# The first stage of a two-stage transformer kernel in groups of four batches instead of pairs

### What does this kernel compute?

```python
mod = (_silu(c) @ wmod).reshape(16, 6, 1, 128)
sa, ca, ga, sb, cb, gb = (mod[:, i] for i in range(6))
ga = (2 * (ga >= 0) - 1) * maximum(abs(ga), 0.25)      # gb likewise
h = _layernorm(x) * (1 + ca) + sa
x = x + ga * attn(h)        # softmax(causal((h Wq)(h Wk)^T) / sqrt(128)) (h Wv) Wo
h = _layernorm(x) * (1 + cb) + sb
x = x + gb * ffn(h)         # six layers: local attention, then gelu feed-forward, each with token shift
```

### Which lines change?

The first stage is rewritten. It works on four groups of four batches (eight tiles), with two groups in flight that use different PSUM banks (`E_BANKS`, `O_BANKS`). Means, squares, sums of squares and scalings run once for eight tiles. Centring, residual and the second modulation move to GpSimd. The first modulation is applied by channel when the transposed tiles are copied out of PSUM. Wq Wk^T and Wv Wo are multiplied once ahead of the stage, so that each batch has one projection for the scores and one for the values, and no output projection. The softmax is divided by its sum together with the gate, behind the attention, and not on the probabilities. The modulation rows are computed for all 16 batches at once; those that are needed in every partition go through DRAM and come back as broadcasts. The weight products of layers 0 and 1 are made in the third step of the stage's loop, those of the other layers behind it. The stream's frames are the same. Cut to its core, the diff is:

```diff
+            sp.wait_ge(gate_done, 1)
+            sp.dma_start(mod_dram[:, :], rows[:].rearrange("b k d -> b (k d)")).then_inc(rows_out, 16)
+            sp.wait_ge(rows_out, 16)
+
+            def spread(dst, k, done):
+                sp.dma_start(dst, mod_dram[:, k * D:(k + 1) * D].rearrange("(o b) d -> o b d", o=1).to_broadcast([P, B, D])).then_inc(done, 16)
+
+            spread(gate1, 0, gate1_in)
+            load_x(2)
+            spread(scale2, 2, scale2_in)
+            spread(shift2, 1, shift2_in)
+            load_x(3)
...
+            def s_centre(k, g):
+                tiles, _ = group(g)
+                pool.wait_ge(s_mean[k], g + 1)
+                nc.gpsimd.tensor_tensor(x[:, tiles, :], x1[:, tiles, :], nmean[k][:, :, None].to_broadcast([P, GT, D]), ALU.add).then_inc(s_cen[k], 1)
+
...
+            def s_residual(g):
+                tiles, _ = group(g)
+                pool.wait_ge(s_gated, GT * (g + 1))
+                nc.gpsimd.tensor_tensor(x1[:, tiles, :], x1[:, tiles, :], x[:, tiles, :], ALU.add).then_inc(s_xn, 1)
...
+            def s_modulate(g):
+                tiles, _ = group(g)
+                both = x[:, tiles, :].rearrange("p (b t) d -> p b t d", t=TPB)
+                scale, shift = (buf[:, g * GB:(g + 1) * GB, None, :].to_broadcast([P, GB, TPB, D]) for buf in (scale2, shift2))
+                if g == 0:
+                    pool.wait_ge(scale2_in, 16)
+                    pool.wait_ge(shift2_in, 16)
+                pool.wait_ge(s_norm[1], g + 1)
+                nc.gpsimd.tensor_tensor(both, both, scale, ALU.mult).then_inc(s_scaled, 1)
+                pool.wait_ge(s_scaled, g + 1)
+                nc.gpsimd.tensor_tensor(both, both, shift, ALU.add).then_inc(x_full, 1)
+
...
+            def s_gain(L):
+                if L == 0:
+                    pool.wait_ge(prep_in, 16 * N_PREP)
+                if L > 1:
+                    pool.wait_ge(w1c_mm, L - 1)
+                nc.gpsimd.tensor_tensor(w1g[L % 2], w1_all[:, L], lng[:, L:L + 1].to_broadcast([P, 2 * F]), ALU.mult).then_inc(w1g_done, 1)
+
+            s_centre(0, 0)
+            s_inverse(0, 0)
+            s_centre(0, 1)
+            s_inverse(0, 1)
+            for g in range(GROUPS):
+                s_residual(g)
+                s_centre(1, g)
+                if g + 2 < GROUPS:
+                    s_centre(0, g + 2)
+                s_inverse(1, g)
+                if g + 2 < GROUPS:
+                    s_inverse(0, g + 2)
+                s_modulate(g)
+                if g == 1:
+                    pool.wait_ge(rest_in, 16 * N_REST)
+                    new_tables(0)
+                    s_gain(0)
+                    s_gain(1)
+                if g == 2:
+                    s_gain(2)
+            s_gain(3)
+            s_gain(4)
+            s_gain(5)
...
+            pool.wait_ge(s_pT, B)
+            nc.gpsimd.memset(kT[:, :, 0:WIN], 0.0).then_inc(zeroed, 1)
+            pool.wait_ge(w1c_mm, DEPTH)
+            pool.wait_ge(bias_mm, DEPTH)
+            nc.gpsimd.memset(vw[:, 0, 0, :], 0.0).then_inc(zeroed, 1)
+            for L in range(1, DEPTH):
                 new_tables(L)
...
+            def s_squares(k, g):
+                tiles, _ = group(g)
+                act.wait_ge(s_cen[k], g + 1)
...
+                nc.scalar.activation(squares[:], x[:, tiles, :], ACT.Square, scale=RMS_SCALE).then_inc(s_sq[k], 1)
...
+            for g in range(GROUPS):
+                if g + 1 < GROUPS:
+                    s_exps(g + 1)
+                s_squares(1, g)
+                if g + 2 < GROUPS:
+                    s_squares(0, g + 2)
+                if g == GROUPS - 2:
+                    s_weights(0)
+                if g + 1 < GROUPS:
+                    s_p_copy(g + 1)
+                if g + 2 < GROUPS:
+                    s_key_copy(g + 2)
+                if g == GROUPS - 2:
+                    s_weights(1)
+            for L in range(2, DEPTH):
+                s_weights(L)
...
+            def s_mean_of(k, g):
+                tiles, _ = group(g)
+                if k:
+                    dve.wait_ge(s_xn, g + 1)
+                else:
+                    dve.wait_ge(x_in[g], 16)
+                nc.vector.tensor_reduce(tsum[k][:], x1[:, tiles, :], AX.X, ALU.add).then_inc(s_sum[k], 1)
+                dve.wait_ge(s_sum[k], g + 1)
+                dve.wait_ge(s_cen[k], g)
+                nc.vector.tensor_scalar(nmean[k][:], tsum[k][:], -1.0 / D, None, ALU.mult).then_inc(s_mean[k], 1)
+
+            def s_square_sum(k, g):
+                dve.wait_ge(s_sq[k], g + 1)
+                dve.wait_ge(s_var[k], g)
+                nc.vector.tensor_reduce(ssq[k][:], squares[:], AX.X, ALU.add).then_inc(s_ssq[k], 1)
+
+            def s_normed(k, g):
+                tiles, _ = group(g)
+                dve.wait_ge(s_rstd[k], g + 1)
+                nc.vector.tensor_tensor(x[:, tiles, :], x[:, tiles, :], rstd[k][:, :, None].to_broadcast([P, GT, D]), ALU.mult).then_inc(s_norm[k], 1)
+
+            def s_h_copy(g):
+                _, banks = group(g)
+                for i in range(GB):
+                    dve.wait_ge(s_hT, 2 * g + i // 2 + 1)
+                    b = g * GB + i
+                    nc.vector.tensor_scalar(h1T[g % 2][:, i], banks[2 + i // 2][:, i % 2 * S:(i % 2 + 1) * S], modT[:, 1, b:b + 1], modT[:, 0, b:b + 1],
+                                            ALU.mult, ALU.add).then_inc(s_hTc, 1)
+
...
+            def s_gate(g):
+                _, banks = group(g)
+                if g == 0:
+                    dve.wait_ge(gate1_in, 16)
+                dve.wait_ge(s_inv, g + 1)
+                for i in range(GB):
+                    dve.wait_ge(s_att, 2 * g + i // 2 + 1)
+                    for t in range(TPB):
+                        at = t * GB + i
+                        nc.vector.scalar_tensor_tensor(out=x[:, g * GT + i * TPB + t, :], in0=banks[i // 2][:, (i % 2 * TPB + t) * D:(i % 2 * TPB + t + 1) * D],
+                                                       scalar=rin1[:, g % 2, at:at + 1], in1=gate1[:, g * GB + i, :],
...
+            s_v_copy(0)
+            s_square_sum(0, 1)
+            s_maxima(0)
+            s_normed(0, 1)
+            s_h_copy(1)
+            s_inverses(0)
+            s_v_copy(1)
+            for g in range(GROUPS):
+                s_gate(g)
+                if g + 1 < GROUPS:
+                    s_maxima(g + 1)
+                if g + 2 < GROUPS:
+                    s_mean_of(0, g + 2)
+                s_mean_of(1, g)
+                s_square_sum(1, g)
+                if g + 2 < GROUPS:
+                    s_square_sum(0, g + 2)
+                if g + 1 < GROUPS:
+                    s_inverses(g + 1)
+                if g + 2 < GROUPS:
+                    s_normed(0, g + 2)
+                    s_h_copy(g + 2)
+                    s_v_copy(g + 2)
+                s_normed(1, g)
...
+            def s_project(g):
+                _, banks = group(g)
+                if g > 1:
+                    pe.wait_ge(s_gated, GT * (g - 1))
+                if g == 1:
+                    pe.wait_ge(fold_done, 1)
+                for i in range(2):
+                    pe.wait_ge(s_hTc, GB * g + 2 * i + 2)
+                    mm(banks[i], fold_qk, h1T[g % 2][:, 2 * i:2 * i + 2, :].rearrange("p b t -> p (b t)"), start=True, stop=True).then_inc(s_aT, 1)
+                pe.wait_ge(s_hTc, GB * g + GB)
+                for i in range(2):
+                    for t in range(4):
+                        last = mm(banks[2 + i][:, t * D:(t + 1) * D], h1T[g % 2][:, 2 * i + t // 2, t % 2 * P:(t % 2 + 1) * P], fold_vo, start=True, stop=True)
+                    last.then_inc(s_v, 1)
+
...
+            def s_weights(L):
+                if L == 0:
+                    pe.wait_ge(s_pTc, (GROUPS - 1) * GB)
+                    pe.wait_ge(s_gated, (GROUPS - 1) * GT)
+                    pe.wait_ge(prep_in, 16 * N_PREP)
+                    pe.wait_ge(rest_in, 16 * N_REST)
+                pe.wait_ge(w1g_done, L + 1)
+                if L:
+                    pe.wait_ge(w1c_done, L)
+                for i in range(2):
+                    last = mm(E_BANKS[2 + i][:, 0:F], center[:], w1g[L % 2][:, i * F:(i + 1) * F], start=True, stop=True)
+                last.then_inc(w1c_mm, 1)
+                if L:
+                    pe.wait_ge(bias_done, L)
+                for i in range(2):
+                    mm(E_BANKS[i][0:1, 0:F], lnb[:, L:L + 1], w1_all[:, L, i * F:(i + 1) * F], start=True, stop=False)
+                    last = mm(E_BANKS[i][0:1, 0:F], ident[0:DEPTH, L:L + 1], b1_all[:, i * F:(i + 1) * F], start=False, stop=True)
+                last.then_inc(bias_mm, 1)
+
+            s_turn(0)
+            s_project(0)
+            s_scores(0)
+            s_turn(1)
+            s_p_turn(0)
+            s_project(1)
+            for g in range(GROUPS):
+                s_outputs(g)
+                if g + 1 < GROUPS:
+                    s_scores(g + 1)
```

(169 more changed lines are left out.)

286 lines of the change are left out of this document (87 added, 199 removed).

### Where does the old version spend its time?

The page is one execution under the profiler, slowest core; times in us unless marked ns, Lnnn a source line. Parts: engine busy times, 40 slices in busy tenths (PEclk is TensorE's granted clock), DMA queues, the critical chain, the costliest instruction groups (busy, mean ns, idle before and its releaser), DMA issues. The chain is left out here.

```text
span 3464.4 us, 162598 instructions
## 1 busy us (share of the span) xinstructions
PE 3295.8 (95%) x64545; PEld 2420.1 (70%) x64545; DVE 2657.1 (77%) x3954; ACT 2427.6 (70%) x4543; POOL 2461.7 (71%) x2109
## 2 busy tenths in 40 slices
PE   4557999999999999999999999999999999999996
PEld 3444777777777777777777777777777777777775
DVE  5656877877878778778778778778778778777784
ACT  3334777777777777777777777777777777777774
POOL 1216777777777777777777777777777777777773
PEclk9778999999999999999999999999999999999998
DMA  3002222223222223222223222223222223222221
GB/s 98 13 5 63 60 65 58 57 66 93 56 64 62 56 61 99 56 58 68 56 58 99 60 58 63 61 58 94 65 58 58 66 58 88 66 61 56 62 64 49
DMA packets 148071, 217.66 MB, mean 63 GB/s; under 512 B 31013, under 2 KB 48563, under 8 KB 148025
## 3 DMA queue, kind: packets, MB, share of 16 engines
q1 hardware_dynamic: 148026, 217.08, 23.4%
HBM read 24.01 MB, written 4.21 MB: 8 GB/s over the span
## 5 line engine op out<-in xcount | busy, mean ns | idle before, releaser
L424 POOL TENSOR_TENSOR rsum<-rsum,rn 128x1024 f32<-128x1024 f32 x384 | 726.8, 1903 | 416.2 <-DVE rn L834 416.1
L416 POOL TENSOR_TENSOR rsum<-prod 128x512 f32<-128x512 f32 x768 | 971.5, 1276 | 40.6 <-DVE prod L811 29.2
L811 DVE TENSOR_TENSOR prod<-gp,tables 128x1024 f32<-128x1024 f32 x768 | 920.0, 1218 | 33.2 <-ACT sq L556 21.8
L1036 PE MATMUL gp<-wqkv,yT 128*128 128x512 f32 x1536 | 799.5, 603 | 2.1 <-DVE prod L811 1.4
L556 ACT ACTIVATE sq<-gp 128x512 f32<-128x512 f32 x768 | 459.8, 599 | 171.0 <-PE gp L1036 146.4
L430 POOL TENSOR_TENSOR pr<-pr,pinv 128x1024 f32<-128x1024 f32 x192 | 365.3, 1903 | 211.1 <-DVE pinv L857 211.1
L564 ACT ACTIVATE qT<-tp 128x512 f32<-128x512 f32 x384 | 229.3, 597 | 394.4 <-PE tp L1046 394.2
L1046 PEld LDWEIGHTS tp<-ident,rsum 128*128 128x128 f32 x3072 | 369.0, 142 | 162.9 <-ACT qT L564 64.7
L1046 PE MATMUL tp<-ident,rsum 128*128 128x128 f32 x3072 | 469.2, 275 | 4.2 <-POOL rsum L424 2.4
L818 DVE TENSOR_REDUCE n<-sq 128x16 f32<-128x1024 f32 x384 | 457.4, 1212 | 11.0 <-ACT sq L556 0.4
L1091 PEld LDWEIGHTS zp<-wo,oT 128*128 128x128 f32 x3072 | 375.4, 193 | 92.9 <-issue 92.3
(11 more groups left out here) (241 smaller groups left out, 5058.8 us busy)
## 6 DMA issues: line engine op xcount, KB each, us to landing
vw<-v SPq DMA_DIRECT2D x1152, 128.0 KB, 2.3
vw<-v SPq DMA_DIRECT2D x576, 64.0 KB, 2.1
wqkv<-in_L_ffn_Wqkv SPq DMA_DIRECT2D x24, 256.0 KB, 4.0
wqkv<-in_L_ffn_Wqkv SPq DMA_DIRECT2D x6, 512.0 KB, 4.4
wo<-in_L_ffn_Wo SPq DMA_DIRECT2D x24, 128.0 KB, 2.9
x<-in_L_attn_x SPq DMA_DIRECT2D x4, 512.0 KB, 8.8
out<-x SPq DMA_DIRECT2D x4, 512.0 KB, 4.4
x<-in_L_ffn_W SPq DMA_DIRECT2D x1, 2046.0 KB
```

Of the source, the lines that this page charges most:

```text
L416: nc.gpsimd.tensor_tensor(rsum[:, c].rearrange("p (h x d) -> p h x d", x=2, d=DH // 2), straight, crossed[:, :, ::-1, :], ALU.add).then_in ...
L424: nc.gpsimd.tensor_tensor(both, both, rn[:, 2 * i * HPC:(2 * i + 2) * HPC, None].to_broadcast([P, 2 * HPC, DH]), ALU.mult).then_inc(rot_do ...
L811: nc.vector.tensor_tensor(prod[:, c % 2].rearrange("p (w h d) -> p w h d", w=2, d=DH), G[c % 2][:, None, :].to_broadcast([P, 2, CH]).rearr ...
L1036: last = mm(G[c % 2], yT[:, s, 0:P], wqkv[:, CHUNK_COL[c]:CHUNK_COL[c] + CH], start=True, stop=True)
```

### How long did it take before?

| | |
|---|---|
| median of three runs | 3467.43 us (3461.94 to 3469.16) |
| the profiled execution's own time | 3466.16 us |
| its span | 3464.4 us |
| TensorE busy | 3295.8 us (95%) |
| VectorE busy | 2657.1 us (77%) |
| GpSimd busy | 2461.7 us (71%) |
| ScalarE busy | 2427.6 us (70%) |

### What happened to the run time?

Faster: a run takes 2.7% less time than it did.

| | before | changed |
|---|---|---|
| median | 3466.85 us (4 runs, 3461.94 to 3469.16) | 3371.27 us (4 runs, 3367.30 to 3373.01) |
| span of the profiled execution | 3464.4 us | 3365.5 us |
| the stage's first operation on VectorE (before: a copy for the first modulation; changed: the first sum of a mean) | 17.63 us | 13.79 us |
| last tile of `x` written | 262.33 us | 145.57 us |
| stream's first copy | 269.65 us | 171.73 us |

The kernel became faster: the ratio is 0.9725, with a 95% interval of 0.9708 to 0.9741, or 95.6 us. The stream's first copy comes 97.9 us earlier and the span ends 98.9 us earlier, so the gain comes from ahead of the stream.

A forecast was written before the change was run, and what follows sets the result against it. TensorE bounds the stream, a chain of short dependent steps the first stage. Head to about 50 us, last tile about 130, about 25 more: stream starts near 156 instead of 269.65, 114 us earlier, giving 3354 us, range 3334 to 3378.

The forecast's parts named there:

- The stage lies ahead of the stream: First stage, wholly before the untouched stream: the end moves by what the stream's first copy moves, 114 us earlier.
- The head, until the first group's gate: Start of the first stage, with the modulation ahead of the first mean and two groups filled: lasts until about 50 us.
- VectorE has some 63 us of work, GpSimd about 48: First stage, four groups: total work of these two engines by the wide durations, neither being the limit.
- A step, from one group's gate to the next one's: First stage, gate through copies: 22 to 25 us while the next group is fed, 13 to 18 in the last two.
- The weight products and tables behind the last tile: Between last tile and stream: last layers' gain and bias products and ten rotary tables add about 25 us.
- The way to slower: First stage: DRAM broadcasts and weights queued behind them delay the stream past 277 us, time 3475 us; slower 0.02.

### Why the time fell by 96 us and not by 113

The forecast was 3354 us, 113 us below the kernel before; 3371.3 us were measured.

**The main cause of the outcome: more batches share each trip through the engines' hand-offs.** The changed operations were also run with fewer batches in work at once. With two batches at once the stream's first copy came at 270.3 us, no earlier than in the kernel before (269.7). With one group of four at a time it came at 205.3 us, with two groups of two in flight at 197.9, and with the change's two groups of four at 171.7. (The times were 3475.3, 3403.0, 3402.4 and 3371.3 us.) A step's cost for two batches was 30.6 us before. With the change's operations it was 28.5 us for two batches alone, 20.6 (half of 41.2) for four alone, 17.1 for two groups of two in flight, and 14.0 (half of 28.05) for two groups of four. A trip is a row of dependent operations on five engines: when the batches of a lone group doubled, it lengthened from 28.5 to 41.2 us. TensorE's clock explains a small part of this at most: in the middle of the run with two batches alone TensorE was busy for about 11.5 us of a step, so even twice the clock would save at most some 5.7 of its 28.5 us (an estimate from these two figures).

The leaner work for each batch counts too, but it is given back elsewhere. In the kernel before, without the modulation of later batches the stream started 28.7 us earlier, and with the folded products alone (without the two weight products that they need) 23.2 us earlier. In the run of the changed operations with two batches at once the last tile came at 247.5 us, only 14.9 us earlier than before, and the stretch from there to the stream was 15.5 us longer. In the changed kernel that stretch grew from 7.3 to 26.2 us. Ten tables stand there in both kernels; the weight products of four layers, for which TensorE works 17.4 us, are new. What else takes back the leaner work isn't shown. Candidates are the norms' passes, which went to GpSimd, where at full width two of three kinds take 2.34 us; the two batches of the kernel before, which run as staggered chains, where a single group doesn't; and TensorE's clock. Folding and modulation weren't undone inside the changed kernel.

The steps of the prediction, one by one:

- *The stage lies ahead of the stream, and the end moves by what the stream's first copy moves.* Right: 97.9 us earlier at that copy, 98.9 us at the end of the span.
- *The head, until the first group's gate, lasts until about 50 us.* Right: the first gate came at 46.97 us.
- *VectorE has some 63 us of work, GpSimd about 48, and neither is the limit.* VectorE had 64.6 us. GpSimd had 58.1 us in the passes that were counted: residual and modulation took 2.34 us each, not 1.90, and the power of eight columns 1.65 us.
- *A step, from one group's gate to the next one's, takes 22 to 25 us while a further group is fed, and 13 to 18 us in the last two, so the last tile stands at about 130.* This is the step that failed. The steps took 28.0, 28.1, 22.2 and 20.3 us, and the last tile was written at 145.6 us: 15.6 of the 17.3 us between forecast and measured time. The chain was counted by its own operations, and what stands ahead of them in GpSimd's program was left out. Each residual but the first stood behind the second modulation of the group before it, the third also behind two tables and two gains, the fourth behind a gain: after their gates had ended, the second, third and fourth groups' residuals waited 2.9, 6.7 and 1.7 us. With nothing but GpSimd's order changed the last tile came 4.3 us earlier, and the kernel took 3361.0 us, 10.3 us less (7.8 us, when each is compared with the kernel before measured beside it). So not all of these waits came back: two of VectorE's scalings were now held up by a moved modulation (3.35 and 3.37 us in place of 1.23), and another modulation held the last group's norm back by 2.3 us. The rest of that gain is the stretch behind the last tile, 3.9 us shorter under a higher granted clock. GpSimd's order doesn't explain the first step: its residual started 0.07 us behind its gate, and the step took 28.0 us even so. There TensorE's granted clock was 0.76, while the forecast took a matmul's duration from the stream, at 1.00, and GpSimd's passes were longer than forecast. What the clock and the longer passes cost wasn't measured by itself, so how the 15.6 us divide stays open beyond those 4.3.
- *The weight products and tables behind the last tile add about 25 us.* Right in size, 26.2 us, and partly by luck: with GpSimd's other order the same products ran under a higher clock and the stretch was 22.3 us. The tables were not hidden before either: all ten ran behind the last tile.
- *The way to slower: the broadcasts through DRAM hold the groups back.* It didn't happen: no wait of the first stage's gates or modulations names a DMA. The first gate waited 0.76 us, for TensorE.

The sum came out right in direction and inside the range; its centre was 17 us too early mainly by that one term.

### What carries over to other kernels?

Where no engine is full and a stage moves at the pace of a dependent chain, count how many independent pieces are in one trip: from two batches at once, groups twice as wide alone brought the stream forward by 65 us here and two groups in flight alone by 72, and each still brought 26 to 34 us on top of the other. When a chain is summed for a forecast, walk every engine's program in its order and ask what stands ahead of each link; work off the chain (a previous group's last pass, a table) can delay it. What moving that work gains depends on what it meets in its new place: of 11.3 us of such waits 4.3 came back at the last tile. Take the duration of an operation from a row with the same operands, and not from one of the same width.

### What did the runs show of the hardware?

A VectorE pass with two SBUF operands and a GpSimd pass did not run side by side. The scaling of 1024 columns took 1.23 us alone. Started 0.07 us behind a GpSimd multiplication of 2.34 us it took 3.35 us, which is the 2.27 us until the multiplication ended and 1.08 us after that; GpSimd's next pass in turn took 3.22 us in place of 2.34. The same pair of operations met once more in that run, and the scaling took 3.37 us. A VectorE sum over SBUF was not held up: it took 1.21 us at 80.03 us in the changed kernel, while GpSimd's residual ran from 80.00 us. The Trainium skill, in SBUF — State Buffer, section "SBUF: two separate sides", says that the port pair these two engines share is a lock that one instruction holds until it ends; the trace agrees, with 3.35 us against 1.23.

On GpSimd the second operand mattered: 1024 columns with one number per tile took 1.89 us, with a second operand of rows 2.34 us. The power of 8 columns took 1.65 us and that of 4 columns, in the kernels with groups of two, 1.02 us, so it grows with the columns even at this size and stood twice in each group's chain.
